# Another order of the steps in the first node stage, and one conversion less

## The edit

The lists of steps of VectorE, TensorE and ScalarE get another order, some steps there and on GpSimd other lags, and the conversion of the expert's index to a float is dropped: the comparison reads the integer index itself.

```diff
@@ -1100,7 +1099,7 @@
                     if t + 9 < NT:
                         edge_rows(t + 9)
 
-                tiles_in_turn(NT, ((3, average), (9, pairwise(root1)), (6, pairwise(minus_mean1)), (15, fourwise(minus_mean2)),
+                tiles_in_turn(NT, ((2, average), (9, pairwise(root1)), (5, pairwise(minus_mean1)), (15, fourwise(minus_mean2)),
                                     (20, fourwise(root2)), (1, later_rows)))
 
             @block.vector
@@ -1228,17 +1227,12 @@
                     dve.wait_ge(c_m8, t + 1)
                     nc.vector.max_index(i8[:, h, :], m8[:, h, :], hb[:, h, FC:FC + NE]).then_inc(c_i8, 1)
 
-                def number_f(t):
-                    h = t % 2
-                    dve.wait_ge(c_i8, t + 1)
-                    nc.vector.tensor_copy(ix[:, h, :], i8[:, h, 0:1]).then_inc(c_ix, 1)
-
                 def one_hot(t):
                     h = t % 2
                     if t >= 2:
                         dve.wait_ge(c_trh, t - 1)
-                    dve.wait_ge(c_ix, t + 1)
-                    nc.vector.tensor_tensor(hm[:, h, FC:FC + P], iota3[:], ix[:, h, :].to_broadcast([P, P]),
+                    dve.wait_ge(c_i8, t + 1)
+                    nc.vector.tensor_tensor(hm[:, h, FC:FC + P], iota3[:], i8[:, h, 0:1].to_broadcast([P, P]),
                                             ALU.is_equal).then_inc(c_oh, 1)
 
                 def routed(t):
@@ -1279,11 +1273,10 @@
                     nc.vector.tensor_tensor(sB[:, b % 5, 6, n], sB[:, b % 5, 6, n], dis[:, own], ALU.add).then_inc(c_sc, 1)
 
                 tiles_in_turn(NT, (
-                    (11, hidden), (5, negative), (0, once(larger, 0)), (21, fourwise(slopes)), (11, best), (2, listed_part),
-                    (0, once(below, 0)), (21, fourwise(shifts)), (11, its_number), (2, self_part),
-                    (0, once(edge_share, 1)), (21, fourwise(shifts_up)), (11, number_f), (4, positive),
-                    (0, once(weight_sum, 1)), (11, one_hot), (0, once(inverse, 1)), (14, add_experts), (11, routed),
-                    (0, once(shares, 1))))
+                    (2, listed_part), (2, self_part), (11, hidden), (14, add_experts), (11, best), (0, once(larger, 0)),
+                    (22, fourwise(slopes)), (11, its_number), (0, once(below, 0)), (0, once(edge_share, 1)),
+                    (22, fourwise(shifts)), (11, one_hot), (0, once(weight_sum, 1)), (22, fourwise(shifts_up)),
+                    (3, positive), (0, once(inverse, 1)), (4, negative), (0, once(shares, 1)), (11, routed)))
 
             @block.tensor
             def _(pe):
@@ -1318,7 +1311,7 @@
 
                     nc.tensor.matmul(bank[3 + 4 * h], hTb[:, h, :], b2p[:], start=False, stop=True).then_inc(c_dn, 1)
 
-                tiles_in_turn(NT, ((8, turn1), (9, up), (12, turn_h), (13, down)))
+                tiles_in_turn(NT, ((10, up), (13, down), (8, turn1), (12, turn_h)))
 
             @block.scalar
             def _(act):
@@ -1380,8 +1373,8 @@
                     act.activation(gs[:, t % 6, :], x2[:, t % 12, :], ACT.Identity, scale=sum2(t, 5),
                                    bias=sum2(t, 6)).then_inc(c_gs, 1)
 
-                tiles_in_turn(NT, ((4, exp_of), (8, spread1), (0, exp_group), (12, copy_h), (19, spread2), (8, copy1),
-                                   (25, scaled)))
+                tiles_in_turn(NT, ((3, exp_of), (7, spread1), (8, copy1), (12, copy_h), (19, spread2), (25, scaled),
+                                   (0, exp_group)))
         end_phase(pc)
```

More of the change, by code:

```diff
@@ L974, in gnn_ffn @@
         i8 = sb("i8", [P, 2, 8], U32, pc)
-        ix = sb("ix", [P, 2, 1], F32, pc)
         hm = sb("hm", [P, 2, FC + P], F32, pc)
@@ L984, in gnn_ffn @@
         (c_mn, c_df, c_f, c_s, c_den, c_rd, c_w, c_ta, c_ts, c_o, c_ex, c_xq, c_x1, c_nm, c_sq, c_ve, c_rs,
-         c_tr1, c_x1T, c_up, c_hb, c_m8, c_i8, c_ix, c_oh, c_hm, c_trh, c_hT, c_dn, c_x2, c_nm2, c_sq2, c_ve2, c_rs2,
+         c_tr1, c_x1T, c_up, c_hb, c_m8, c_i8, c_oh, c_hm, c_trh, c_hT, c_dn, c_x2, c_nm2, c_sq2, c_ve2, c_rs2,
          c_sc, c_gs, c_b2) = (
-            sem("c_" + n) for n in ("mn df f s den rd w ta ts o ex xq x1 nm sq ve rs tr1 x1T up hb m8 i8 ix oh hm "
+            sem("c_" + n) for n in ("mn df f s den rd w ta ts o ex xq x1 nm sq ve rs tr1 x1T up hb m8 i8 oh hm "
                                     "trh hT dn x2 nm2 sq2 ve2 rs2 sc gs b2").split())
```

## What the kernel has to compute

```python
out = segment_sum(w[:, :, None] * x_l[src], dst)      # listed edges; the loop edge is kept apart
out = out.reshape(n, H * C) + bias
x1 = x_norm + elu(out)                                # _layernorm(x), and + x around it
...
xf = _layernorm(x1)
router_logits = xf @ Wr + br
topk_logits, topk_idx = jax.lax.top_k(router_logits, 1)
for e in range(8):
    h = jax.nn.relu(xf @ W1[e] + b1[e])
    oe = h @ W2[e] + b2[e]
    out = out + jnp.where(topk_idx == e, gate * oe, 0.0)   # the softmax over one value is 1
x2 = x1 + out
```

## The kernel as it stood

| | before |
|---|---|
| median of three runs | 2768.4 us |
| profiled execution, its own time | 2774.72 us |
| span of its profile | 2773.0 us |
| TensorE busy, whole span | 2132.3 us (77%) |
| VectorE busy | 1835.0 us (66%) |
| GpSimd busy | 1793.9 us (65%) |
| ScalarE busy | 925.5 us (33%) |
| DMA, mean over the span | 252 GB/s |

### Profiler output for the unedited kernel

The page is one execution under the profiler, slowest core; times in us unless marked ns, Lnnn a source line. Parts: engine busy times, 40 slices in busy tenths (PEclk is TensorE's granted clock), DMA queues, the critical chain, the costliest instruction groups (busy, mean ns, idle before and its releaser), DMA issues. The chain is left out here.

```text
span 2773.0 us, 43557 instructions
## 1 busy us (share of the span) xinstructions
PE 2132.3 (77%) x11528; PEld 1265.9 (46%) x11554; DVE 1835.0 (66%) x5185; ACT 925.5 (33%) x2016; POOL 1793.9 (65%) x2144
## 2 busy tenths in 40 slices
PE   8999999957777729999978959999997576774000
PEld 3444444435655526666644426666664344442000
DVE  5777766635555469999941126777778577776666
ACT  1111111115555424777764415555555000000000
POOL 3555555577777357888637735777776665564776
PEclk9999999978999859999989979999998699898555
DMA  5655555548999656888749956666773699997999
GB/s 199 227 189 190 183 181 186 187 153 287 309 312 306 210 161 197 256 261 265 233 168 385 405 196 210 213 221 213 217 217 107 203 385 374 367 347 254 380 384 348
DMA packets 361541, 699.30 MB, mean 252 GB/s; under 512 B 51513, under 2 KB 85139, under 8 KB 361297
## 3 DMA queue, kind: packets, MB, share of 16 engines
q1 hardware_dynamic: 239816, 399.95, 42.1%
q0 software_dynamic: 76720, 218.39, 24.1%
q10 hardware_dynamic: 44761, 78.17, 7.8%
HBM read 426.08 MB, written 287.44 MB: 257 GB/s over the span
## 5 line engine op out<-in xcount | busy, mean ns | idle before, releaser
L2079 POOL DMA_INDIRECT xg<-n_rows,ids x219 | 219.3, 1001 | 129.4 <-PE psum L154 82.1
L148 PE MATMUL psum<-wl,xT 128*128 128x512 f32 x632 | 288.8, 599 | 0.0
L148 PE MATMUL psum<-wg,yT 128*128 128x512 f32 x632 | 286.1, 596 | 0.0
L148 PE MATMUL psum<-wr,xT 128*128 128x512 f32 x632 | 284.1, 592 | 0.0
L337 ACT ACTIVATE xb<-xa,xsc 128x512 f32<-128x512 f32 x79 | 64.2, 814 | 480.0 <-POOL xsc L397 480.0
L154 PE MATMUL psum<-ident,xg 128*128 128x128 f32 x876 | 142.5, 303 | 101.2 <-DVE gT L2194 85.5
L384 POOL TENSOR_TENSOR ve<-mv,epst 128x1 f32<-128x1 f32 x79 | 50.9, 645 | 254.5 <-DVE mv L439 254.5
L2251 POOL DMA_INDIRECT q<-slot_outputs,qs x158 | 167.2, 1058 | 71.9 <-issue 47.9
L1654 POOL DMA_INDIRECT slot_tokens<-sl x158 | 167.0, 1057 | 70.3 <-issue 63.4
L148 PEld LDWEIGHTS psum<-wr,xT 128*128 128x128 f32 x632 | 120.1, 190 | 151.2 <-issue 151.2
L148 PE MATMUL psum<-wc,x1T 128*128 128x264 f32 x632 | 162.6, 401 | 33.1 <-DVE hb L1218 24.8
(11 more groups left out here) (322 smaller groups left out, 5323.3 us busy)
## 6 DMA issues: line engine op xcount, KB each, us to landing
slot_outputs<-yo ACTq DMA_DIRECT2D x54, 1024.0 KB
x_rows<-x SPq DMA_DIRECT2D x158, 256.0 KB, 3.1
edge_sums<-eo SPq DMA_DIRECT2D x29, 1056.0 KB, 7.2
edge_sums<-go SPq DMA_DIRECT2D x29, 1024.0 KB
xT<-in_xTt SPq DMA_DIRECT2D x79, 256.0 KB
xl_rows<-xl SPq DMA_DIRECT2D x79, 256.0 KB
xr_rows<-xr SPq DMA_DIRECT2D x79, 256.0 KB
residual_rows<-xb SPq DMA_DIRECT2D x79, 256.0 KB
```

The costliest lines, as they stand in the source:

```text
L148: last = nc.tensor.matmul(ps, lhs[:, k, :], rhs[:, k, :], start=(k == 0), stop=(k == DK - 1))
L2079: pool.indirect_dma_start(xg[:, t % 8, :], None, XN3, bass.IndirectOffsetOnAxis(ids[:, t:t + 1], 0), bounds_check=NP - 1, oob_is_err=False ...
```

## Measured

New time over old: 1.0033, so close to no change.

The change made the kernel slower: 2778.08 us (median of 25 runs, 2765.76 to 2790.03) against 2769.04 us for the kernel before (26 runs beside them, 2763.81 to 2778.26). The ratio is 1.0033, with a 95% interval of 1.0023 to 1.0042. The profiled execution took 2776.93 us, its span is 2775.2 us.

The account below looks back on a forecast made before the run. VectorE was taken to set the pace at 4.91 us a tile, with TensorE's 4.58 us as floor. A turn of 4.70 us gave 79 x 0.21 = 17 us less: 2751 us, range 2740 to 2766.

Parts of the forecast that it names:

- The masking of the hidden values: Last step of VectorE's turn: median 884 ns, shortest 414; read as held by GpSimd's sum, 0.47 us lost per tile.
- the two PSUM steps: VectorE steps put right behind the products with the search and one-hot, to meet GpSimd's sum; together estimated at 1.5 us.
- The step that failed: GpSimd's sum starts right behind the second product; PSUM steps, search and one-hot run in its shadow, masking long after.
- the first late step: First of three late VectorE steps, behind the work in the sum's shadow: still loses about 0.3 us to the sum.
- The length that I gave the sum: GpSimd's sum of the two products was taken to last 1.85 us, read from the timeline.
- The second term: VectorE's maximum, its index and one-hot now follow each other closely; named among the losses, without a size of its own.
- my 4.30 us at best: VectorE's turn per tile at best, after taking off 0.47 us of stall and 0.14 us for the dropped conversion.
- the 4.70 us that I took: Turn per tile assumed for the forecast: 79 x 0.21 = 17 us gained, 2751 us.
- its record of 142 ns: Recorded length of VectorE's index conversion, counted as 0.14 us a tile saved by dropping it.
- The floor: TensorE needs 0.933 x 4.91 = 4.58 us a tile, so at most 0.33 us a tile can be had.
- the other side: Stall moves to first late step at 0.47 us, chain costs 0.15 us net: 5.05 us a tile, 2779 us; slower 0.09.

## Looking back

### Why the prediction was wrong

The forecast was 2751 us, 17 us faster, with a range up to 2766 us. The kernel took 2778.08 us, 9 us more than the 2769.04 before.

**What was right.** VectorE sets the pace in the changed stage, and a part of its busy time is waiting for GpSimd. The masking of the hidden values took 884 ns in the median before and 419 after. With GpSimd's sum of the two products cut to 16 of 512 columns in the old order, the masking took 415 ns and the kernel 2730.43 us. So the sum held it, and nothing else. The Trainium skill, SBUF — State Buffer, "Who interferes with whom", says that a VectorE instruction with two SBUF inputs contends with a GpSimd instruction that reads SBUF, and, under "Summary: rules for kernel authors", that the second to issue waits until the first is done. These traces agree where the sum is under way: held steps with two SBUF sources end 0.02 to 0.3 us behind it, steps with one source or with a PSUM source (MAX8, the two PSUM steps) run beside it at their usual length. That the second to issue waits does not hold in every case, as the last section shows.

**The step that failed.** A turn is one round of the engines' lists, one tile for each step. I placed GpSimd's sum right behind the second product in every turn, since the one turn that I read showed it so, and reckoned that the two PSUM steps, the search for the expert and the one-hot would fill the time in which the sum runs (its shadow), with about 0.3 us left to the first late step. The trace has four different turns. In the old order the sum started about 1 us late in one turn of four; in the new one in two of four, behind GpSimd's small steps and its gather of edge rows. GpSimd's own timeline before such a late sum, after the change, with the second product and the one-hot of VectorE:

```profile
1233.26 1.26 POOL L1058 TENSOR_TENSOR oc<-ta,ts 128x512 f32<-128x512 f32 x1 [2.80 <-DVE ta L1182]
1234.61 0.31 POOL L1072 TENSOR_SCALAR sA<-sA 128x2 f32<-128x2 f32 x1
...
1235.01 1.06 POOL L1075 TENSOR_TENSOR sA<-sA,mhalf 128x2 f32<-128x2 f32 x1
...
1236.06 0.44 POOL L1065 TENSOR_SCALAR sA<-sA 128x2 f32<-128x2 f32 x1
...
1236.48 0.64 POOL L1083 TENSOR_SCALAR sB<-sB 128x4 f32<-128x4 f32 x1
...
1236.94 0.68 DVE L1189 TENSOR_TENSOR ts<-li,fe 128x512 f32<-128x512 f32 x1
...
1237.29 1.34 POOL L1049 DMA_INDIRECT ai<-edge_sums,nodeq  x1 [0.18 <-issue]
...
1238.66 1.28 POOL L1058 TENSOR_TENSOR oc<-ta,ts 128x512 f32<-128x512 f32 x1
...
1239.10 1.01 DVE L1235 TENSOR_TENSOR hm<-iota,i 128x128 f32<-128x128 f32 x1
```

Between the two sums lie 1238.66 - 1234.52 = 4.14 us of other work, where GpSimd waited 2.80 us in front of the first of them: it is overloaded in one turn and idle in another. The second product had ended at 1237.62. The late sum then meets the one-hot, which has two SBUF sources too and which I had counted as filling; here it takes 1.01 us for 0.28. The trace before had shown a one-hot held already, in the longest of them (281 ns in the median, 1356 at most):

```profile
L1241 DVE TENSOR_TENSOR hm<-iota,ix x79: 275/281/1356, 1040.4 to 1421.2; 128x128 f32<-128x128 f32 x79
```

In the other late turn it meets `larger` (the larger of two attention scores, 128x32 values, done once in four turns), which I had not looked at: 1.34 us for 0.18. A third small step, `slopes`, is held by 0.28 us in a turn with the sum on time. They lost what the masking had gained: 2.17 us held in four turns, for 2.04 before.

The length that I gave the sum was wrong too, in the other direction:

```profile
L1059 POOL TENSOR_TENSOR oc<-ta,ts x79: 1277/1851/2074, 1007.7 to 1385.2; 128x512 f32<-128x512 f32 x79
```

```profile
L1058 POOL TENSOR_TENSOR oc<-ta,ts x79: 1257/1272/1577, 1001.6 to 1384.5; 128x512 f32<-128x512 f32 x79
```

The 1.85 us before hold some 0.58 us in which the sum itself was held; after the change it takes 1.27. The 0.3 us that I left to the first late step are not there: `positive`, the first of the late steps, keeps its 0.68 us in all four turns.

**The main cause, shown.** The new order is slower because GpSimd's sum, late by 1 us in two turns of four, holds VectorE there for as long as the old order's did elsewhere, so that the expected gain is not had, and a dependent chain of small steps is left to pay for: 2778.08 us for 2769.04. With 70 gathers taken from GpSimd (plain loads of the same size on another queue, so that the indirection is left out) the changed kernel took 2752.3 us and the kernel before 2762.3 us: the new order then wins 10 us. With nothing left out, and one gather of four put off to the turn where GpSimd idles, the changed kernel took 2768.84 us, ratio 0.9988 (0.9973 to 1.0004) in place of 1.0033: one late sum of the two was gone, and the whole loss with it.

**The second term, under-sized.** The search for the expert is now the maximum, its index and the one-hot in a row, each reading the last one's result. I named that and gave it no price of its own; between my 4.30 us at best, the 0.3 us of the late step and the 4.70 us that I took, 0.1 us is left for it. One such turn after the change:

```profile
1234.03 0.17 DVE L1223 MAX8 m<-hb 128x8 f32<-128x8 f32 x1
...
1234.24 0.09 DVE L1228 MATCH_VALUE_LOAD i<-m,hb 128x8 f32 x1
1234.32 0.16 DVE L1228 FIND_INDEX8 i<-m,hb 128x8 uint32<-128x8 f32 x1
1234.58 0.29 DVE L1235 TENSOR_TENSOR hm<-iota,i 128x128 f32<-128x128 f32 x1
```

Start to start, MAX8 takes 0.21 us and FIND_INDEX8 0.26, for 0.08 each in the old order, where another step stood behind each. In the mean over all turns that is 0.06 + 0.09 us more, and the one-hot takes 0.03 us more, against 0.063 us start to start that the dropped conversion gave back (its record of 142 ns, which I had subtracted, overlapped its neighbours): 0.12 us a tile net. With the sum cut to 16 columns in both, so that nothing is held, the new order took 2738.15 and the old 2730.43 us, 8 us more, though with intervals that overlap; in the traces it is 4.64 for 4.51 us a tile.

**The sizes together.** In four turns: held time +0.13 us, the rest +0.51 us, so 0.16 us a tile. The rest is 18.54 us for 18.03, and with the sum cut to 16 columns, where nothing is held, four turns take 18.57 for 18.05: the two parts add up. The whole stage takes 461.5 us for 451.6. Of these 9.9 us, 5.2 lie between the first and the last second product (382.9 us for 377.7), 1.3 ahead of the first and 3.4 behind the last, where the pipeline fills and drains. The new order pays some 3 us at these ends in the other pairs too: with the gathers taken from GpSimd it gains 11.6 us between the products and 8.5 in the whole stage, with the sum cut it loses 9.3 and 12.3. Which step does it is not shown, and the new lists of TensorE and ScalarE were not tried alone. The two profiled executions differ by only 2.2 us in all, because the stage ahead of this one, where the code is the same, happened to take 7.3 us less in the second.

**The floor and the other side.** I limited the gain by TensorE at 4.58 us a tile, worked out from its busy share. That was wrong as well: it went at 4.51 us in the run with the sum cut to 16 columns in the old order. Lateness of the sum mattered before that floor could. The case that I gave as the strongest on the other side (the stall moves at its full size, the chain costs 0.15 us more than the conversion gives back, 2779 us) is near what happened. But the held steps are small ones and not the first of the late steps, and the chain costs 0.12 us net.

### What to carry to other kernels

Where two engines exclude each other, moving work into the other engine's shadow needs the start of that shadow in every turn of the pattern, not in one: read a full period, and look at what the other engine does before the operation that holds. Even out that engine's small work and gathers over the period first; here one gather of four moved by two turns was worth as much as the whole reordering lost. Beside a GpSimd step like this sum, a VectorE step was a filler only with at most one SBUF source, and small dependent steps should keep another step between them.

### What the runs showed of the hardware

The record of an instruction contains the time in which it is held, on both sides. GpSimd's sum has a median of 1851 ns in the old order and 1272 in the new, where VectorE's two-source steps no longer overlap its start. With 16 columns its median is 0.21 us in the new order and 0.80 in the old one. One turn of the kernel before shows what holds it:

```profile
1240.08 0.68 DVE L1199 SCALAR_TENSOR_TENSOR xq<-oc,xx 128x512 f32<-128x512 f32 x1
...
1240.24 1.85 POOL L1059 TENSOR_TENSOR oc<-ta,ts 128x512 f32<-128x512 f32 x1 [0.55 <-issue]
...
1240.68 0.28 DVE L1241 TENSOR_TENSOR hm<-iota,ix 128x128 f32<-128x128 f32 x1
```

The one-hot starts 0.44 us behind the sum and yet runs at its usual 0.28 us, right behind `positive`; both have two SBUF sources. With 16 columns one such sum ran from 1219.86 to 1220.88 us, while VectorE started three steps with two SBUF sources at 1219.82, 1220.42 and 1220.52, all of usual length. So the one that issued later did not always wait: a row of VectorE steps can hold a GpSimd step longer than the first of them lasts.

In the new order GpSimd's steps on four values pay instead: one rose from 0.19 to 0.73 us, at the time of VectorE's `positive`:

```profile
1240.03 0.68 DVE L1198 SCALAR_TENSOR_TENSOR xq<-oc,xx 128x512 f32<-128x512 f32 x1
1240.03 0.73 POOL L1088 TENSOR_SCALAR sB<-sB 128x4 f32<-128x4 f32 x1
```

So a part of VectorE's "busy" of 98 to 100% is waiting, and so is most of a mean of 1254 ns for 32 values a partition. The Trainium skill, VectorE: DVE Perf Modes, "The DRAIN you can't avoid", says that the next operation does not start until the pipe is empty, that one which is not held starts earlier, and that in its test of eight copies a semaphore after each cost nothing extra. The traces agree with the second: independent small steps start 0.08 us apart though each is recorded as 0.15 us long. They differ from the third: one that waits for the result in front of it starts 0.21 or 0.26 us later.
